# Graph attention and masked attention in one software pipeline: masks moved from TensorE to VectorE, and three engine queues reordered

## The edit

The identity matmuls of `mask4` are left out in stages A (two per turn) and B (one). VectorE adds the mask and takes the maximum of each 128x128 tile in one instruction, negated, so the exponential has `scale=-1.0`. The turn's lists change too. TensorE: the second head product comes ahead of the additive transposes; h_t uses bank b6 in place of b7. ScalarE: the high half of gat2 moves from the end of a turn into the next turn; the exponentials of stage C come ahead of those of stage A; both copies of head products come ahead of the copies of transposes. VectorE: both halves of stage C's maxima come early, then the low halves of hid and gat_g, the residual sum y2, and the additive maxima; the additive normalisation comes behind that of the first attention half.

```diff
     ("proj", "b7", "E", "y2_ready"), ("qk_scores_0", "d0", "C", "qk_exp_0"), ("qk_scores_1", "d1", "C", "qk_exp_1"),
-    ("ffn1", "b4", "D", "hid_high"), ("wh2_0", "b5", "B", "wh2_ready_0"), ("h_t", "b7", "D", "h_t_ready"),
+    ("ffn1", "b4", "D", "hid_high"), ("wh2_0", "b5", "B", "wh2_ready_0"), ("h_t", "b6", "D", "h_t_ready"),
     ("ffn2", "b4", "D", "y_ready"), ("wh2_1", "b7", "B", "wh2_ready_1"), ("wh_0", "d0", "A", "wh_ready_0"),
...
         qk_pt = sb("qk_pt", [P, RT, OB, G, P])
-        gap = sb("gap", [P, 2])
+        gap = sb("gap", [P, 5])
         qk_sum = sb("qk_sum", [P, RT, OB * G])
...
                         by_graph = ps[:].rearrange("p (h b m) -> p b h m", h=2, b=G)
-                        pe.matmul(ps[:], ident_b[:], mask4[:].rearrange("p a n -> p (a n)"), start=True, stop=True)
                         for b in range(G):
                             pe.matmul(by_graph[:, b], f_t[:, b, :], pick_r[:, 2 * hp:2 * hp + 2, :],
-                                      start=False, stop=False, skip_group_check=True)
+                                      start=(b == 0), stop=False, skip_group_check=True)
                         for h in range(2):
...
+                    wh_product(1)
                     pe.wait_ge(dve_done["add_norm"], n_a)
...
                         mm.then_inc(pe_done[f"p_t_done_{hp}"], 1)
-                    wh_product(1)
...
                     pe.wait_ge(dve_done["f2_t_ready"], n_b)
-                    pe.matmul(ps[:, 0:G * P], ident_b[:], mask4[:, 0:G, :].rearrange("p a n -> p (a n)"),
-                              start=True, stop=True)
                     pe.matmul(ps[:, 0:G * P], pick2_r[:, 1, :], f2_t[:].rearrange("p b n -> p (b n)"),
-                              start=False, stop=True, skip_group_check=True).then_inc(pe_done["add2_scores_done"], 1)
+                              start=True, stop=True).then_inc(pe_done["add2_scores_done"], 1)
                 if C:
...
                     act.wait_ge(prepared["b1_ready"], 1)
-                if A:
-                    for hp in range(HA // 2):
-                        act.wait_ge(pe_done[f"add_scores_done_{hp}"], n_a)
-                        act.activation(flat(add_p[:, 2 * hp:2 * hp + 2], "h b m"), at(f"add_scores_{hp}")[:], ACT.Copy,
-                                       scale=SLOPE).then_inc(act_done[f"slope_{hp}"], 1)
+                def slope(hp):
+                    act.wait_ge(pe_done[f"add_scores_done_{hp}"], n_a)
+                    act.activation(flat(add_p[:, 2 * hp:2 * hp + 2], "h b m"), at(f"add_scores_{hp}")[:], ACT.Copy,
+                                   scale=SLOPE).then_inc(act_done[f"slope_{hp}"], 1)
+
+                if A:
+                    slope(0)
+                if D:
+                    act.wait_ge(dve_done["gat2_ready"], n_d)
+                    act.activation(gat2_gp[0][:], gat2_g, ACT.Copy).then_inc(act_done["gat2_high"], 1)
+                if A:
+                    slope(1)
                 if O:
...
                         t = add_p[:, j // G, j % G, :]
-                        a = act.activation(t, t, ACT.Exp, bias=add_max[:, j:j + 1], accum_out=add_sum[:, j:j + 1])
+                        a = act.activation(t, t, ACT.Exp, bias=add_max[:, j:j + 1], scale=-1.0,
+                                           accum_out=add_sum[:, j:j + 1])
                     a.then_inc(act_done[f"add_exp_{hp}"], 1)
...
-                if A:
-                    add_exp(0)
+                def qk_exp(half):
+                    act.wait_ge(dve_done[f"qk_max_{half}"], n_c)
+                    mx = flat(qk_max[:, 2 * half:2 * half + 2], "r j")
+                    sums = flat(qk_sum[:, 2 * half:2 * half + 2], "r j")
+                    for j in range(2 * OB * G):
+                        r, ob, b = 2 * half + j // (OB * G), j // G % OB, j % G
+                        a = act.activation(qk_p[:, r, ob, b, :], at(f"qk_scores_{half}")[:, j * P:(j + 1) * P], ACT.Exp,
+                                           bias=mx[:, j:j + 1], scale=-1.0, accum_out=sums[:, j:j + 1])
+                    a.then_inc(act_done[f"qk_exp_{half}"], 1)
+
...
                     a.then_inc(act_done["hid_high"], 1)
-                if A:
-                    add_exp(1)
+                if C:
+                    qk_exp(0)
                 if D:
...
-
-                def qk_exp(half):
-                    act.wait_ge(dve_done[f"qk_max_{half}"], n_c)
-                    mx = flat(qk_max[:, 2 * half:2 * half + 2], "r j")
-                    sums = flat(qk_sum[:, 2 * half:2 * half + 2], "r j")
-                    for j in range(2 * OB * G):
-                        r, ob, b = 2 * half + j // (OB * G), j // G % OB, j % G
-                        a = act.activation(qk_p[:, r, ob, b, :], at(f"qk_scores_{half}")[:, j * P:(j + 1) * P], ACT.Exp,
-                                           bias=mx[:, j:j + 1], scale=-1.0, accum_out=sums[:, j:j + 1])
-                    a.then_inc(act_done[f"qk_exp_{half}"], 1)
-
-                if C:
-                    qk_exp(0)
+                if C:
                     qk_exp(1)
+                if A:
+                    add_exp(0)
+                    add_exp(1)
...
                     wh_copy(0)
+                    wh_copy(1)
                     for hp in range(HA // 2):
...
                             .then_inc(act_done[f"p_t_ready_{hp}"], 1)
-                    wh_copy(1)
...
                     for b in range(G):
-                        a = act.activation(add2_p[:, b], add2_p[:, b], ACT.Exp, bias=add2_max[:, b:b + 1],
+                        a = act.activation(add2_p[:, b], add2_p[:, b], ACT.Exp, bias=add2_max[:, b:b + 1], scale=-1.0,
                                            accum_out=add2_sum[:, b:b + 1])
...
                                    bias=-1.0).then_inc(act_done["gat2_exp"], 1)
-                if B:
-                    act.wait_ge(dve_done["gat2_ready"], n_b)
-                    act.activation(gat2_gp[0][:], gat2_g, ACT.Copy).then_inc(act_done["gat2_high"], 1)
...
                     dve.wait_ge(prepared["b1_ready"], 1)
-                if A:
-                    for hp in range(HA // 2):
-                        dve.wait_ge(act_done[f"slope_{hp}"], n_a)
-                        p2 = flat(add_p[:, 2 * hp:2 * hp + 2], "h b m")
-                        dve.tensor_tensor(p2, at(f"add_scores_{hp}")[:], p2, ALU.max)\
-                            .then_inc(dve_done[f"leaky_{hp}"], 1)
-                        dve.wait_ge(dve_done[f"leaky_{hp}"], n_a)
-                        dve.tensor_reduce(add_max[:, hp * HA // 2 * G:(hp + 1) * HA // 2 * G],
-                                          add_p[:, 2 * hp:2 * hp + 2].rearrange("p h b m -> p (h b) m"), AX, ALU.max,
-                                          negate=True).then_inc(dve_done[f"add_max_{hp}"], 1)
+
+                def leaky(hp):
+                    dve.wait_ge(act_done[f"slope_{hp}"], n_a)
+                    p2 = flat(add_p[:, 2 * hp:2 * hp + 2], "h b m")
+                    dve.tensor_tensor(p2, at(f"add_scores_{hp}")[:], p2, ALU.max)\
+                        .then_inc(dve_done[f"leaky_{hp}"], 1)
+
+                def add_minus_max(hp):
+                    dve.wait_ge(dve_done[f"leaky_{hp}"], n_a)
+                    dve.memset(gap[:, 2 + hp:3 + hp], 0.0)
+                    for j in range(hp * HA // 2 * G, (hp + 1) * HA // 2 * G):
+                        p = add_p[:, j // G, j % G, :]
+                        d = dve.tensor_tensor_reduce(out=p, in0=p, in1=mask4[:, 0, :], scale=-1.0, scalar=3e38, op0=ALU.add,
+                                                     op1=ALU.min, accum_out=add_max[:, j:j + 1])
+                    d.then_inc(dve_done[f"add_max_{hp}"], 1)
+
+                if A:
+                    leaky(0)
+                if D:
+                    dve.wait_ge(act_done["gat2_high"], n_d)
+                    dve.tensor_tensor(flat(gat2_gp[1][:], "k b n"), flat(gat2_g, "k b n"),
+                                      flat(gat2_gp[0][:], "k b n").bitcast(F32), ALU.subtract).then_inc(dve_done["gat2_low"], 1)
+                if A:
+                    leaky(1)
...
                     qk_minus_max(0)
+                    qk_minus_max(1)
+                if D:
+                    dve.wait_ge(act_done["hid_high"], n_d)
+                    dve.tensor_tensor(flat(hid_p[1][:], "k b n"), flat(hid[:], "k b n"),
+                                      flat(hid_p[0][:], "k b n").bitcast(F32), ALU.subtract).then_inc(dve_done["hid_low"], 1)
+                if B:
+                    dve.wait_ge(dve_done["gat_high_1"], n_b)
+                    dve.tensor_tensor(flat(gat_gp[1][:, 1], "k n"), gat_g[:, 1, :], flat(gat_gp[0][:, 1], "k n").bitcast(F32),
+                                      ALU.subtract).then_inc(dve_done["gat_low_1"], 1)
                 if E:
...
                                       ALU.add).then_inc(dve_done["y2_ready"], 1)
-                if D:
```

(82 more changed lines are left out.)

## The computation

```python
def gat_heads(x, adj, W, a):
    Wh = einsum('bnf,hfo->bhno', x, W)
    f1 = einsum('bhno,ho->bhn', Wh, a[:, :O]); f2 = einsum('bhno,ho->bhn', Wh, a[:, O:])
    e = f1[:, :, :, None] + f2[:, :, None, :]
    e = where(e > 0, e, 0.01 * e)
    e = where(adj > 0, e, -1e9)
    return einsum('bhnm,bhmo->bhno', softmax(e), Wh)

h = elu(gat_heads(x, adj, W_heads, a_heads))              # 4 heads, concatenated: 1024 features
out = elu(gat_heads(h, adj, W_out, a_out))                # 1 head
y = relu(out @ w1 + b1) @ w2 + b2 + out
x = layernorm(x + layernorm(y) * gamma + beta)
q, k, v = split_heads(x @ Wq.T + bq), ...                 # 8 heads of 32
scores = where(adj == 0, -inf, q @ k.T / sqrt(32))
x = layernorm(x + (softmax(scores) @ v) @ Wo.T + bo)
```

## Where the time went without the edit

| | before |
|---|---|
| median of three runs | 1150.6 us |
| profiled execution, its own time / span | 1149.9 us / 1147.7 us |
| TensorE matmul / weight load busy | 1094.7 us (95%) / 1017.5 us (89%) |
| VectorE busy | 908.8 us (79%) |
| ScalarE busy | 888.4 us (77%) |
| GpSimd busy | 387.0 us (34%) |
| mean granted TensorE clock | 0.986 of full |
| chain that ended last | TensorE 91%, VectorE 4%, ScalarE 2% |

### Profiler output for the unedited kernel

One profiled execution on the slowest core, in us unless ns is written; L12 is line 12 of the kernel. 1 busy time (PEld: TensorE's weight loads), 2 busy tenths in 40 slices (PEclk: granted clock), 3 DMA queues, 4 the chain that ended last, 5 costly groups with the idle time before them and its releaser, 6 DMA issues.

```text
span 1147.7 us, 27154 instructions
## 1 busy us (share of the span) xinstructions
PE 1094.7 (95%) x9688; PEld 1017.5 (89%) x9688; DVE 908.8 (79%) x2735; ACT 888.4 (77%) x2733; POOL 387.0 (34%) x496
## 2 busy tenths in 40 slices
PE   5889999999999999999999999999999999999874
PEld 5778999999999999999999999999999999999863
DVE  2557788888888888888888888888888888888754
ACT  4457778888877887888778788877878887787664
POOL 1233244232333424233343323334333333432421
PEclk9999999999999999999999999999999999999987
DMA  8000000000000000000000000000000000000000
GB/s 268 20 19 20 20 2 29 29 29 29 28 27 3 24 27 27 27 27 27 11 16 27 27 27 27 27 20 8 27 27 27 27 27 27 0 18 20 10 11 28
DMA packets 27874, 32.34 MB, mean 28 GB/s; under 512 B 2694, under 2 KB 23434, under 8 KB 27578
## 3 DMA queue, kind: packets, MB, share of 16 engines
q1 hardware_dynamic: 27184, 31.47, 8.9%
q10 hardware_dynamic: 650, 0.34, 0.1%
HBM read 23.41 MB, written 8.39 MB: 28 GB/s over the span
## 4 chain that ended last, share of the span: by engine, by line
PE 91%; DVE 4%; ACT 2%; issue 1%; DMA 0%; POOL 0%; ACTq 0%; POOLq 0%; DVEq 0%
PE b L383 40%; PE d L383 15%; PE d L560 10%; PE d L534 5%; PE b L646 3%; PE d L436 3%; PE b L625 3%; PE b L523 2%; PE b L580 1%; PE b L599 1%; PE b L421 1%; PE b L424 1%; PE b L419 1%; PE b L487 1%; PE b L374 1%
## 5 line engine op out<-in xcount | busy, mean ns | idle before, releaser
L717 ACT ACTIVATE qk_p<-d,qk_max 128x128 f32<-128x128 f32 x512 | 179.3, 411 | 2.5 <-DVE qk_max L978 2.5
L879 POOL TENSOR_TENSOR h_res<-h_res,b_r 128x256 f32<-128x256 f32 x64 | 46.6, 748 | 304.2 <-ACT h_res L708 304.2
L383 PE MATMUL b<-wo_w_high,gat_gp_high 128*128 128x258 f32 x512 | 144.9, 283 | 2.5 <-DVE add_p L965 2.5
L856 POOL TENSOR_TENSOR vare<-mv,eps 128x2 f32<-128x2 f32 x96 | 62.2, 648 | 250.9 <-DVE mv L942 250.9
L383 PE MATMUL b<-wo_w_high,gat_gp_low 128*128 128x258 f32 x512 | 144.4, 282 | 0.0
L383 PE MATMUL b<-wo_w_low,gat_gp_high 128*128 128x258 f32 x512 | 144.1, 282 | 0.0
L727 ACT ACTIVATE wh<-d 128x1024 f32<-128x1024 f32 x64 | 65.6, 1025 | 93.2 <-PE d L383 93.2
L904 POOL TENSOR_TENSOR gat_gp_low<-gat_g,gat_gp_high 128x1024 fp32r<-128x1024 f32 x32 | 77.1, 2409 | 165.5 <-ACT gat_gp_high L803 165.5
L978 DVE CUSTOM_DVE_ANT_0 d<-d,mask 128x128 f32<-128x128 f32 x512 | 130.3, 328 | 2.0 <-issue 2.0
L560 PE MATMUL d<-add_pt,wh 128*128 128x128 f32 x1024 | 128.0, 278 | 3.2 <-ACT wh L727 3.2
L560 PEld LDWEIGHTS d<-add_pt,wh 128*128 128x128 f32 x1024 | 119.2, 192 | 10.6 <-issue 9.9
(11 more groups left out here) (182 smaller groups left out, 3576.6 us busy)
## 6 DMA issues: line engine op xcount, KB each, us to landing
x_in<-in_xT SPq DMA_DIRECT2D x32, 256.0 KB, 3.2
x_res<-in_x SPq DMA_DIRECT2D x32, 256.0 KB, 3.2
out_x<-out_s SPq DMA_DIRECT2D x32, 256.0 KB, 2.2
gat_g<-in_W_headsT SPq DMA_DIRECT2D x1, 1024.0 KB, 5.2
wh<-in_W_heads SPq DMA_DIRECT2D x2, 512.0 KB, 7.9
qk_p<-in_W_outT SPq DMA_DIRECT2D x1, 1024.0 KB, 11.1
shared<-in_W_out SPq DMA_DIRECT2D x1, 1024.0 KB, 13.5
qk_pt<-in_w SPq DMA_DIRECT2D x2, 256.0 KB, 9.0
```

The source lines that it names most:

```text
L383: mm = pe.matmul(dst, lhs[a][k], rhs[b][k], start=(k == 0 and i == 0), stop=(k == n - 1 and i == 2))
L717: a = act.activation(qk_p[:, r, ob, b, :], at(f"qk_scores_{half}")[:, j * P:(j + 1) * P], ACT.Exp, bias=mx[:, j:j + 1], scale=-1.0, accum_ ...
L856: pool.tensor_tensor(vare[:], var, eps[:], ALU.add).then_inc(vare_ready, 1)
L879: p = pool.tensor_tensor(h_res[:, b], h_res[:, b], b2_r[:], ALU.add)
```

## Timing with the edit

The edit cost 0.9% of the run time.

The changed kernel took 1160.3 us (median of four runs, 1159.6 to 1161.8) against 1150.1 us for the kernel before in the same rounds: a ratio of 1.009, with a 95% interval of 1.007 to 1.011. The forecast was 1144 us, faster; the time lies outside its range and on the other side.

The account below looks back on a forecast made before the run. The prediction took TensorE, without a gap in steady turns, to set the time: 1150.6 - 18 (mask products) + 10 (v's wait) + 1.5 (residual sum and q), about 1144 us, range 1134 to 1150.

Parts of the forecast that it names:

- v waits about 0.35 us a turn: Value product v, bank b6: waits for ScalarE's copies about 0.35 us in 29 turns, 10 us back.
- TensorE has no gap, so each instruction taken out is worth its full pace: Steady turns on TensorE: three mask products taken out gain about 0.56 us a turn, 18 us over 32 turns.
- y2 as done 0.1 us ahead of need: VectorE's residual sum before the second wh2 product: in time; with the shorter stretch to q, 1 to 2 us in all.
- The forecast's own way to a loss: VectorE's residual sum: 0.25 us late each turn, 8 us more, kernel 1152 us; slower by over 0.2% had chance 0.07.
- filling and draining about nothing: First and last turns of the pipeline: the change costs about nothing there.
- if v doesn't wait, 1133 us: Value product v: without its wait for bank b6, the kernel takes about 1133 us.
- the forecast 0.7 us a turn: Masks on VectorE: eight short instructions replace two reductions, about 0.7 us more per turn, inside some 4 us of idle time.

## Afterwards

### Why the prediction was wrong

The prediction had the right mechanism for the largest loss and the wrong size for it, and two other terms wrong; together they turned a forecast gain of 6 us into a loss of 10.

**The main cause, outright.** The value product v writes the PSUM bank that the second additive transpose used. With both head products ahead of the transposes, ScalarE still has a head copy and two transpose copies to do when TensorE wants that bank, and TensorE's weight loader stood idle 0.58 us in each of 29 turns, 16.9 us. With v alone moved to a bank that is free, and the small f2 transposes put in its place, the kernel took 1142.9 us in place of 1160.3, and the steady turn fell from 33.55 to 32.94 us. Moving the masks alone, with no reordering, gave 1168.7 us; the reordering alone gave 1164.3. Each half of the change loses by itself, and together they lose less.

**Step "v waits about 0.35 us a turn".** This step named the right wait, but mis-sized it: the weight loader waited 0.58 us, and the turn is 0.61 us shorter without the wait, so it cost 17 us and not 10. The copies took 2.0 us, as summed. The error was in when TensorE wants the bank. The chain cuts a product off where the engine behind it is released, and TensorE can start its next product earlier than that cut. In the run with v in the free bank the chain puts v at 615.98 us, while the timeline has its first weight load at 615.71, 0.27 us earlier. In the changed kernel TensorE waits for ScalarE, which itself waits for the result of the head product, and that lead is lost. 0.32 us from the chain (2.07 us of copies less 1.75 us of transposes) and 0.27 of lead make the 0.58 measured. By the Trainium skill, "Perfetto Trace Analysis", section "Tensor Engine Instruction (MATMUL, LD_WEIGHTS)", a signal goes out only after PSUM has acknowledged all bytes, and the profile's end of a product is an estimate. The trace agrees in so far as ScalarE starts its second wh copy at 623.48 us, 0.20 us after TensorE has begun the transposes behind that head product (623.28).

**Step "TensorE has no gap, so each instruction taken out is worth its full pace".** This failed. The three mask products held 0.56 us of the chain, but between the reordered kernel with and without them the turn differs by only 0.22 us and the whole time by 4.0 us. The chain showed TensorE without a break because short waits hide inside product lengths, and the kernel before had at least two of them. Its twelve products of q took 1.60 us where twelve of v took 1.41: q waited for x1 to go through ScalarE and VectorE, and when the second layer's mask product (0.11 us) left the stretch that covers this round trip, the wait grew by 0.11 us, so that product brought nothing. Its ffn2 waited too, for the low half of hid, which VectorE ended at 609.45 us, 0.12 us before ffn2's first weights: ffn2 and the second wh2 product took 4.46 us, and 4.29 with the new order and the masks kept. Without the masks TensorE comes to the second wh2 product sooner than VectorE's residual sum y2, which frees its bank: y2 ended at 614.62 us, the product loaded its first weights at 614.68, and the stretch is back at 4.49 us. The forecast saw y2 as done 0.1 us ahead of need and gave 1 to 2 us in all for it and q. As waits the two cost 0.3 us a turn in the changed kernel; against the kernel before, which had the wait of ffn2, they add 0.14 us, about 4 us in all. The forecast's own way to a loss, y2 late by 0.25 us in each turn, so came true as a wait of 0.2 us, but it added only 0.03 us to the turn and was not what made the kernel slower.

**Step "filling and draining about nothing".** This failed too. The drain became 5.1 us longer. In turns without the first attention layer, ScalarE now works through 2.80 us of exponentials before it copies h_t, and GpSimd and VectorE wait for that copy. With the old order of these two in the drain alone, the kernel took 1156.8 us, 3.5 us less. Of the fill's 1.1 us nothing is shown to be the change: the run whose code differs only in the drain had its first full turn done at 133.19 + 1.04 us, as early as the kernel before (133.27 + 1.05).

**Step "if v doesn't wait, 1133 us".** With v in the free bank it took 1142.9 us. The turn gained 0.37 us there and not 0.56, about 5 us over the steady turns, and the drain was 4.6 us longer than before (85.0 against 80.4 us).

**What held.** VectorE's added work was no limit by itself: with all of it in place and v's bank changed the kernel beats the one before by 7.1 us. Its size did not hold. With the masks moved and no reordering VectorE had 18 us more to do (927.1 against 908.8), near the forecast 0.7 us a turn; in the changed kernel it was 47 us, and the last section shows where about 30 of them come from.

### What to carry to other kernels

When an engine list is reordered, walk the ring of each buffer again: a move that is good for the engine's own order can leave the next user of a bank behind a chain of copies, and exchanging two banks can be worth more than the move (17.4 us here). In a pipeline that one engine binds, size a wait from the start of its next instruction in the timeline and not from the cut of the chain, and compare equal products on the chain (1.60 against 1.41 us) to find waits that no list names: what is taken out ahead of such a wait can bring nothing, as the third mask product here. Look at the drain on its own, where an order chosen for full turns puts other work on the path.

### What the runs showed of the hardware that was not expected

VectorE's mask-and-maximum instruction is slowed when GpSimd adds at the same time. Timeline of the changed kernel, VectorE's additive maxima and GpSimd's two additions:
```profile
614.98 0.28 DVE L974 CUSTOM_DVE_ANT_0 add_p<-add_p,mask 128x128 f32<-128x128 f32 x1
614.99 1.61 POOL L880 TENSOR_TENSOR h_res<-h_res,b_r 128x256 f32<-128x256 f32 x2 [10.07 <-ACT h_res L721]
...
615.19 0.82 DVE L974 CUSTOM_DVE_ANT_0 add_p<-add_p,mask 128x128 f32<-128x128 f32 x1
...
615.95 0.81 DVE L974 CUSTOM_DVE_ANT_0 add_p<-add_p,mask 128x128 f32<-128x128 f32 x1
```
Two of eight instructions take 0.82 and 0.81 us in place of 0.28, one for each addition, and the mean of the group is 406 ns. With the masks alone in the old order, where the two don't meet in the turn that was looked at, the same instruction has a mean of 288 ns. Over 256 instructions these 118 ns make 30 us of VectorE's busy time. By the Trainium skill, "SBUF — State Buffer", section "🔬 SBUF: two separate sides", an operation of VectorE with two SBUF inputs and one of GpSimd that reads SBUF exclude each other for a whole instruction. The trace agrees: both inputs of this one lie in SBUF, and the slow ones last about as long as one addition (1.61 us for two). That it cost the kernel no time was not tested; the list of waits has no wait of TensorE for these maxima.
